# Decay exponents by constant f16 triangles at the head of a step, and a depthwise convolution one step later in SBUF

**Profiler page.** One profiled execution on the slowest core, in us unless ns is written; L12 is line 12 of the kernel. 1 busy time (PEld: TensorE's weight loads), 2 busy tenths in 40 slices (PEclk: granted clock), 3 DMA queues, 4 the chain that ended last, 5 costly groups with the idle time before them and its releaser, 6 DMA issues.

```text
span 8262.9 us, 188918 instructions
## 1 busy us (share of the span) xinstructions
PE 6654.1 (81%) x63132; PEld 3926.3 (48%) x63132; DVE 4702.0 (57%) x9174; ACT 3554.0 (43%) x5277; POOL 2204.9 (27%) x3548
## 2 busy tenths in 40 slices
PE   6666666666666998899899799799799799799766
PEld 2222222222222665565566566466466466466422
DVE  2222222222257677677677577577577577666533
ACT  2222222222223455455455455455455455334355
POOL 0000000000000443444344344344344344344100
PEclk8888888878888999999899899899899899899888
DMA  8989999888866444444444344344344344344599
GB/s 209 239 231 237 238 236 233 235 235 229 235 198 189 139 148 126 133 149 137 121 152 144 112 153 145 108 153 149 107 152 149 110 148 153 118 143 145 221 425 413
DMA packets 902616, 1508.27 MB, mean 183 GB/s; under 512 B 72628, under 2 KB 552468, under 8 KB 860308
## 3 DMA queue, kind: packets, MB, share of 16 engines
q1 hardware_dynamic: 902292, 1504.54, 60.8%
HBM read 949.55 MB, written 554.71 MB: 182 GB/s over the span
## 4 chain that ended last, share of the span: by engine, by line
PE 45%; DVE 9%; issue 7%; DMA 5%; ACT 4%; DVEq 1%; POOL 0%; SPq 0%; ACTq 0%; POOLq 0%
PE bank L1305 6%; PE bank L1312 6%; PE bank L1342 5%; DVE arena L1092 5%; PE bank L1331 3%; DMA result<-arena 3%; PE bank L1364 3%; PE bank L1268 2%; PE bank L1269 2%; PE bank L1270 2%; PE bank L1271 2%; PE bank L1272 2%; PE bank L1282 2%; ACT arena L822 2%; DVE bank L1013 2%
## 5 line engine op out<-in xcount | busy, mean ns | idle before, releaser
L1227 PE MATMUL bank<-arena 32*128 32x512 f16 x15360 | 1019.5, 419 | 837.5 <-DVE arena L937 820.9
L1013 DVE SCALAR_TENSOR_TENSOR bank<-arena,dww,bank 128x512 f32<-128x512 f32 x1536 | 1057.9, 750 | 128.0 <-ACT bank L788 128.0
L1227 PEld LDWEIGHTS bank<-arena 32*128 32x128 f16 x15360 | 416.5, 101 | 1435.6 <-issue 1072.0
L778 ACT ACTIVATE arena<-bank,lin1b 128x512 f32<-128x512 f32 x256 | 176.4, 689 | 1366.2 <-DVE arena L1016 1312.4
L702 POOL TENSOR_TENSOR rs<-ssq,minus_half 128x8 f32<-128x8 f32 x256 | 421.9, 1648 | 1227.5 <-DVE ssq L1115 1227.5
L937 DVE TENSOR_SCALAR arena<-bank 128x512 f32<-128x512 f32 x512 | 329.0, 684 | 603.9 <-PE bank L1227 598.3
L922 DVE TENSOR_TENSOR arena<-arena 128x160 f32<-128x160 f32 x256 | 83.2, 325 | 999.7 <-DMA arena<-in_traw 995.2
L651 POOL COPY arena<-arena 128x32 f32 x192 | 37.3, 233 | 2271.2 <-DMA arena<-in_x 2271.2
L694 POOL TENSOR_TENSOR arena<-arena 128x512 f32<-128x512 f32 x256 | 325.3, 1271 | 1164.6 <-DVE arena L1101 1164.6
L751 ACT ACTIVATE arena<-bank 128x512 f32<-128x512 f32 x512 | 276.2, 591 | 794.7 <-PE bank L1227 790.4
L1092 DVE SCALAR_TENSOR_TENSOR arena<-arena,bank 64x64 f32<-64x64 f32 x2048 | 569.4, 278 | 60.3
(11 more groups left out here) (191 smaller groups left out, 13209.1 us busy)
## 6 DMA issues: line engine op xcount, KB each, us to landing
stack_spill<-arena SPq DMA_DIRECT2D x256, 1024.0 KB, 10.5
arena<-stack_spill SPq DMA_DIRECT2D x257, 512.0 KB, 4.2
arena<-s_spill SPq DMA_DIRECT2D x512, 256.0 KB
arena<-stack_spill SPq DMA_DIRECT2D x514, 192.0 KB, 2.6
arena<-y_spill SPq DMA_DIRECT2D x72, 1024.0 KB, 9.7
arena<-in_traw SPq DMA_DIRECT2D x128, 560.0 KB, 7.3
arena<-center_spill SPq DMA_DIRECT2D x257, 256.0 KB, 4.3
arena<-in_x SPq DMA_DIRECT2D x257, 256.0 KB, 4.7
```

Of the source, the lines that this page charges most:

```text
L1013: dve.scalar_tensor_tensor(rows(acc_odd) if j == 7 else bank_j, block_source(u, j), dww[:, j:j + 1], bank_j, ALU.mult, ALU.add).then_inc(d ...
L1227: ins = mm(bank[r][:], tw[g, j * TG:j * TG + 4 * MB], xx[g, bs, XB + COFF[j]:XB + COFF[j] + W], start=n == 0, stop=n == len(work) - 1)
```

**Starting point.**

- time, median of 3: 8268.22 us
- the profiled execution's own time: 8264.64 us
- its span: 8262.9 us
- busy: TensorE matmul: 6654.1 us (81%)
- busy: VectorE: 4702.0 us (57%)
- busy: ScalarE: 3554.0 us (43%)
- busy: GpSimd: 2204.9 us (27%)

**Task.**

```python
# layer 0: five shifted copies, dilated depthwise convolutions, a pointwise sum over 640 channels
x = conv1x1(y, w4, b4) + shortcut
# layer 1
o = einsum('bihw,io->bohw', x, lin1_w) + lin1_b
o = silu(depthwise_conv3x3(o, dw_w) + dw_b)
s = einsum('bcl,cd->bld', o, fc_in_w)
y1, y2 = mamba2(s, forward), flip(mamba2(flip(s), backward))   # state-space scan over L = 16384
o = batch_norm((y1 + y2) @ fc_out_w)
return sigmoid(einsum('bihw,io->bohw', o, conv4_w) + conv4_b) * x + x

# the scan in mamba2, with dA = exp(dt * -exp(A_log))
h = dA_t * h + dtx_t * B_t
y = h @ C_t
```

**Change tried.**

1. Exponents: the triangle becomes the stationary operand (f16), the moving operand is the triangle times the log decay, 512 columns at once, in two f16 parts (high and low). GpSimd makes four such tiles a step, where it made two in f32. The results go to banks 6 and 7.
2. TensorE's step begins with the exponents; the scores (`pairs`) stand between two parts of the pointwise sum, and lin comes after it. lin now waits for the step's own mixes, since they read the bank that it writes.
3. The block convolution keeps its two running sums in SBUF, is worked on a step later than before (`t.on(4)`), and stands at the head of VectorE's step, behind the scaling of the carried part (`t1`), which belongs to the step before.
4. GpSimd, ScalarE and VectorE get new orders to match.

```diff
-        conv_bank, misc_bank, chain_bank = bank[0], bank[1], bank[6:8]
+        conv_bank, misc_bank, ex_bank = bank[0], bank[1], bank[6:8]
...
+        par_h = [sb(f"par_h{d}", [P, 2, P], F16) for d in "fb"]
...
+        chain = [wk([P, T]) for k in range(2)]
...
-        am = [wk([P, M, P]) for d in "fb"]
+        am = [[wk([P, M, P], F16) for part in "hl"] for d in "fb"]
...
             def params(g):
...
-                for d, mask in enumerate((gt, lt)):
-                    pool.tensor_tensor(am[d][:], mask[:].unsqueeze(1).to_broadcast([P, M, P]),
-                                       pp[g.slot][:, 3, :, d].unsqueeze(2).to_broadcast([P, M, P]), ALU.mult).then_inc(am_done, 1)
+                for d, (mask, first) in enumerate(((le_h, g.i * M), (ge_h, g.i * -M + (NT - 1) * M))):
+                    for part in range(2):
+                        pool.tensor_tensor(am[d][part], mask[:].unsqueeze(1).to_broadcast([P, M, P]),
+                                           par_h[d][:, part, bass.ds(first, M)].unsqueeze(2).to_broadcast([P, M, P]), ALU.mult).then_inc(am_done, 1)
...
             # GpSimd's step
                 if g and known(g) == 0:
                     params(g)
+                if z:
+                    gated(z)
                 if n:
                     correct(n)
+                if g and known(g) != NT - 1:
+                    params(g.back(-1))
                 if z:
                     normed(z)
-                if g:
-                    gated(g)
-                if g and known(g) != NT - 1:
-                    params(g.back(-1))
...
             # ScalarE: inputs
                 act.wait_ge(xv_done, g.count())
+                act.wait_ge(t2_done, g.back(1).count(2))
+                act.activation(xs[:], xv[:], ACT.Silu).then_inc(xs_done, 1)
                 act.wait_ge(yz_done, g.back(1).count())
                 act.activation(zs[:].rearrange("p m d q -> p (m d) q"), xz[:, :, :, 1, :].rearrange("p m d q -> p (m d) q"), ACT.Silu).then_inc(z_done, 1)
-                act.wait_ge(t2_done, g.back(1).count(2))
-                act.activation(xs[:], xv[:], ACT.Silu).then_inc(xs_done, 1)
...
             # ScalarE's step
-                if t:
-                    take_lin(t)
                 if g:
+                    decays(g)
                     inputs(g)
                 if z:
                     squares(z)
-                if g:
-                    decays(g)
                 if t:
                     smooth(t)
+                    take_lin(t)
                 if z:
                     take_y(z)
                 if t:
+                    begin_block_conv(t)
                     late(t)
-                if t:
-                    begin_block_conv(t)
...
             def block_conv(t):
-                u = t.on(3)
+                u = t.on(4)
...
-                    dve.scalar_tensor_tensor(rows(acc_odd) if j == 7 else bank_j, block_source(u, j), dww[:, j:j + 1], bank_j,
+                    dve.scalar_tensor_tensor(rows(acc_odd) if j == 7 else sum_j, block_source(u, j), dww[:, j:j + 1], sum_j,
                                              ALU.mult, ALU.add).then_inc(dw_chain, 1)
...
+            def carried_part(g):
                 dve.wait_ge(in_done, g.count())
+                dve.wait_ge(yz_done, g.back(1).count())
                 dve.tensor_tensor(t1[:], pb[1][:].rearrange("p (m d q) -> p m d q", m=M, d=2),
                                   pp[g.slot][:, 2, :, :].unsqueeze(3).to_broadcast([P, M, 2, DI]), ALU.mult).then_inc(t1_done, 1)
...
             # VectorE's step
+                if z:
+                    carried_part(z)
+                if t:
+                    block_conv(t)
                 if g:
                     value(g)
-                if t:
-                    take_conv(t)
                 if tail:
                     past(g, 0, 1)
+                if z:
+                    norm(z)
                 if g:
                     sources(g)
-                if z:
-                    norm(z)
                 if tail:
                     past(g, 1, 2)
                 if g:
                     mixes(g)
+                if t:
+                    take_conv(t)
+                    borders(t)
                 if tail:
                     past(g, 2, 4)
                 if g:
                     states(g)
-                if t:
-                    borders(t)
                 if tail:
                     past(g, 4, 6)
                 if g:
                     sums(g)
                 if tail:
                     past(g, 6, B - 1)
-                if t:
-                    block_conv(t)
...
             def lin(t, g):
...
-                        pe.wait_ge(m_done, g.back(1).count(2))
+                        pe.wait_ge(m_done, g.count(2))
...
-            def exponents(g):
-                pe.wait_ge(xv_done, g.count())
-                pe.wait_ge(z_done, g.count())
-                for d, (mask, neg) in enumerate(((le, neg_f), (ge, neg_b))):
-                    pe.wait_ge(am_done, g.count(2, d + 1))
-                    mm(pb[2 + d][:], ident_h[:], neg[:].rearrange("p m t -> p (m t)"), start=True, stop=False, skip_group_check=True)
-                    for m in range(M):
-                        ins = mm(pb[2 + d][:, m * P:(m + 1) * P], am[d][:, m, :], mask[:], start=False, stop=m == M - 1, skip_group_check=True)
-                    ins.then_inc(d_done, 1)
+            def exponents(g, tail):
+                pe.wait_ge(l_done, g.back(1).count(2))
+                if tail and known(g) != 0:
+                    pe.wait_ge(st3_done, g.v * (2 * (B - 1)) + ((g.c - 1) * (B - 1) + 6))
+                for d, (mask, neg) in enumerate(((gt_h, neg_f), (lt_h, neg_b))):
+                    pe.wait_ge(am_done, g.count(4, 2 * d + 2))
+                    mm(ex_bank[d][:], ident_h[:], neg[:].rearrange("p m t -> p (m t)"), start=True, stop=False)
+                    mm(ex_bank[d][:], mask[:], am[d][0].rearrange("p m t -> p (m t)"), start=False, stop=False)
+                    mm(ex_bank[d][:], mask[:], am[d][1].rearrange("p m t -> p (m t)"), start=False, stop=True).then_inc(d_done, 1)
...
             # TensorE's step
-                if t:
-                    lin(t, g)
                 if g:
+                    exponents(g, tail)
                     inputs(g)
                 if t:
-                    pointwise(t)
+                    pointwise(t, 0)
                 if tail:
                     past(g, 0, 2)
                 if g:
                     pairs(g, t)
-                    exponents(g)
+                if t:
+                    pointwise(t, 1)
+                    lin(t, g)
                 if tail:
                     past(g, 2, 4)
                 if g:
-                    products(g)
+                    chunk_states(g)
                 if tail:
                     past(g, 4, 5)
                 if z:
                     turned(z, g or z)
                 if tail:
                     past(g, 5, 6)
+                if g:
+                    products(g)
                 if t:
                     fc(t, g)
+                if tail:
+                    past(g, 6, B - 1)
                 if g:
                     carried(g)
-                if tail:
-                    past(g, 6, B - 1)
```

More of the change, by code:

```diff
@@ L182, in program @@
         ident_h = sb("ident_h", [P, P], BF16)
+        le_h = sb("mask_le_h", [P, P], F16)
+        gt_h = sb("mask_gt_h", [P, P], F16)
+        ge_h = sb("mask_ge_h", [P, P], F16)
+        lt_h = sb("mask_lt_h", [P, P], F16)
+        par_h = [sb(f"par_h{d}", [P, 2, P], F16) for d in "fb"]
         neg_f = sb("neg_f", [P, M, P], BF16)
@@ L431, in block_source @@
             return o1[u.slot][:, j // 3:j // 3 + ROWS, j % 3:j % 3 + W]
-        PRE_V, PRE_A = 21, 5
+        PRE_V, PRE_A = 25, 5
         @block.sync
@@ L643, in _ @@
             pool.wait_ge(prep, 19)
-            pool.tensor_copy(ident_h[:], ident[:]).then_inc(prep, 1)
+            for half_mask, mask in ((ident_h, ident), (le_h, le), (gt_h, gt), (ge_h, ge), (lt_h, lt)):
+                pool.tensor_copy(half_mask[:], mask[:]).then_inc(prep, 1)
             pool.wait_ge(ready, 1)
@@ L673, in params @@
                     pool.wait_ge(pre_v, g.b * PRE_V + PRE_V)
-                pool.wait_ge(m_done, g.back(1).count(2))
+                pool.wait_ge(t1_done, g.back(2).count())
                 pool.sem_inc(passed, 1)
@@ L787, in begin_block_conv @@
                     for j in range(2):
-                        act.activation(chain_bank[j][:].rearrange("p (r w) -> p r w", w=W), block_source(u, j), ACT.Copy,
+                        act.activation(chain[j].rearrange("p (r w) -> p r w", w=W), block_source(u, j), ACT.Copy,
                                        scale=dww[:, j:j + 1]).then_inc(begun, 1)
@@ L821, in decays @@
                     act.wait_ge(d_done, g.count(2, d + 1))
```

(50 more changed lines are left out.)

**Predicted.** The prediction took TensorE to set the old pace and a ring through VectorE, about 18.0 us, the new one. Terms of +20, -28, -48 and +6 us gave -50 us, or 8218 us, range 8060 to 8340.

**Outcome.** The kernel now needs 10.2% more time.

The changed kernel takes 9112.01 us (median of 4 runs, 9086.06 to 9125.54) against 8268.4 us: ratio 1.1017, 95% interval 1.0991 to 1.1042. The profiled execution took 9086.06 us, its span is 9084.3 us.

A forecast was written before the change was run, and what follows sets the result against it.

The forecast's parts named there:

- Moving the sums from PSUM to SBUF hardly shortens an operation.: Block convolution on VectorE: its running sums gain little in SBUF, as tensor additions take 0.68 us from either memory.
- the ring of VectorE's operations: Full step: t1 through convolution, norm, mixes, lin, states and carried product to the next t1, about 18.0 us, 0.1 more.
- the rival: Ring closes later through cross-engine handovers and GpSimd's four SBUF tiles: 0.5 us more a step, about 8320 us; slower 0.33.
- TensorE then idles for its saving.: Full step on TensorE: time saved by the new exponents becomes idling, since the ring sets about 18.0 us.
- The saving: Exponents on TensorE: three 512-column matmuls per direction, about 0.65 us, replace four f32 and a mask matmul; 1.0 us less a step.
- The sum: Whole kernel: +20 us full steps, -28 first steps of seven batches, -48 last batch, +6 preparation; -50 us, or 8218 us.
- The last batch: Its 32 steps, where the ring lacks the convolution: about -1.5 us each, -48 us in all.

**Why the prediction was wrong.**

Forecast were 8218 us and a small gain; measured were 9112 us, 10.2% slower. The main cause is the move of the convolution's running sums to SBUF. With both inputs in SBUF its eight operations on VectorE take 7.4 us a step beside a working GpSimd, where they took 5.4; with the sums put back into PSUM and every order as changed (the exponents' results then go to banks 4 and 5) the kernel took 8275 us, 837 us less, and as long as before within 0.2%. Part of the 837 us is TensorE's clock, which falls behind the longer waits.

- **"Moving the sums from PSUM to SBUF hardly shortens an operation."** True of an operation alone: 4.73 us for seven in the batch without scans. The step that failed is the term that this put into the ring of VectorE's operations: the convolution stood there at 5.4 us, as on PSUM, with nothing for GpSimd beside it. I looked at what the operation gains and left the interference with GpSimd to the rival, which gave it, together with later handovers, 0.5 us a step. Measured are 2.2 us a step (20.37 with TensorE kept busy, against 18.21 with the sums in PSUM): about 2.0 in the convolution, most of the rest in norm's operation of 128x8 (0.81 us in the mean, 0.63 with the sums in PSUM). The rival named GpSimd's four new tiles; the operations beside which the convolution's take 1.75 us for 0.74 are two additions of 128x512, which the kernel before has as well. These stretch too, the first from 1.27 to 1.56 us.
- **"TensorE then idles for its saving."** I took that idling as free. The saving was put at 1.0 us, and with a wait of 1.2 us at lin (sums in PSUM) the clock indeed stayed at 2.4 GHz. The contention made the wait 1.9 to 3.6 us, and then 94 of 168 full steps are longer than 20.6 us, the 65 of 23 us and above with TensorE at 1.2 GHz for about half their time. There products took 3.5 us for 1.9 and carried 2.1 for 1.2, both ahead of the next t1. Filling TensorE's wait with 11 unused matmuls gave 8732 us, 380 less, with no full step at 1.2 GHz. The sum had no term for the clock. The Trainium skill describes such a fall in "TensorE: Matmul & The Clock Gate", section "HAM oscillation — how this bites in real kernels": waits between bursts take the clock down again and again, and the work behind each wait starts slow. The trace agrees in part of the steps: the granted clock was 0.54 for 10.9 us behind a wait of 2.6 us, but stayed at 1.00 behind others as long.
- **The ring through VectorE, 18.0 us a step.** Right, to 0.2 us: with the sums in PSUM a step took 18.21 us, TensorE waiting 1.2 us at lin. Its largest miss is norm, 1.26 us where the sum had 0.9, as the operation of 128x8 took 0.62 us beside GpSimd's tiles and 0.17 before. Moving norm and the squares forward, with no work taken away, brought 17.63 us and 8152 us.
- **Where the exponents' saving went.** In the old order the new exponents alone give 8140 us, 1.6% less than before. The new order, whose ring is longer than the old step, costs that gain again: 8275 us with both, sums in PSUM.
- **The last batch, -1.5 us a step.** Too large: its steps went from 18.39 to 18.08 us (means of 28), about 10 us in all where the sum had 48.

So the 844 us are made of about 7 for the order and the exponents together (8275 against 8268), 457 of contention (8732 against 8275) and 380 of lost clock (9112 against 8732). The parts are those of this chain of runs: the clock falls only because the contention makes the wait long, and the filled kernel still waits 1 us at lin. The sums in SBUF in the old order, where VectorE had slack, cost 306 us.

**What to carry to other kernels.**

Before an operand of VectorE is moved from PSUM to SBUF, look which GpSimd instructions run beside it: of the 128x512 operations here those with one SBUF input ran undisturbed, and with two either they or GpSimd's operation beside them was held up. A small one can be held up even with one input, as norm's operation of 128x8 was. When a reorder takes work from the pacing engine, add up the ring that now closes through the other engines; if it is as long as the old step, nothing is won, and a stretched link costs its whole length. A wait of TensorE belongs in the sum with the clock behind it.

**What the runs showed of the hardware.**

- GpSimd's small operations lose most beside the convolution: a copy of 128x16 went from 0.20 to 0.71 us, and three additions of 128x8 from 0.53 to 1.99 us, as each waits for a VectorE operation. On VectorE a TENSOR_SCALAR of 128x8 with one SBUF tensor went from 0.17 to 0.81 us in the mean of the full steps, and to 0.63 with the sums in PSUM, where GpSimd's tiles run beside it.
- The fall of the clock is not the same in every step with the same wait: waits of 2.13 and 3.25 us at lin at 4555 and 4575 us left it at 1.00, and one of 2.56 us at 4327 us was followed by 0.54. Why these differ stays open; no run here separates it.
